# A transformer in float32 on one core: the first attention with weights turned on the host, stacks of 48 rows in two row blocks, half 1 written to scratch from GpSimd's queue, ones column first and one-row spreading products

### What is the reference?

```python
x = L0_attn_x                                  # (4, 256, 256)
sa, ca, ga, sb, cb, gb = (silu(c) @ wmod) split in six; ga, gb kept at least 0.25 away from 0
h = layernorm(x) * (1 + ca) + sa
q, k, v = ((h @ W.T).reshape(B, T, 16, 16).transpose(0, 2, 1, 3) for W in (Wq, Wk, Wv))
att = einsum('bhtd,bhsd->bhts', q, k) / sqrt(16) + causal_mask
z = einsum('bhts,bhsd->bhtd', softmax(att, axis=-1), v)
x = x + ga * (z.transpose(0, 2, 1, 3).reshape(B, T, D) @ Wo.T)
...                                            # 16 experts, top 4, and a shared one;
...                                            # two retention blocks with MLPs; a 2-of-4 sparse MLP
```

### Which lines change?

- The weights of q, k, v and of the output projection come in already turned; the transposes on TensorE and GpSimd's copy of the output weights go. The conditions come as one array and the small vectors as another, so that one transfer replaces several.
- A stack has 48 rows for a head, and two heads stand in one row block from partition 0, two in another from partition 64. The scratch holds three parts of every value, one of them written twice. GpSimd's two large fills become one fill of KS by VectorE. The products of the two row blocks are issued in turns.
- Half 1 is written to the scratch from GpSimd's queue; SyncE's queue waits for it only ahead of unit 5's row of maxima.
- The column of ones is the first of each head, so the denominators lie on rows 0, 32, 64 and 96. VectorE takes the reciprocal of the whole tile of weighted sums (128 x 256), and four products with one row each spread it; the products that gathered the denominators go.
- The order within a unit is another on each engine: VectorE takes the low part of the maxima last, ScalarE the high part of z ahead of that of the maxima, and TensorE spreads the reciprocals of unit u in unit u.

```diff
@@ -78,8 +78,8 @@
             return ctx.enter_context(nc.semaphore(name))
 
 
-        q_scr = nc.dram_tensor("q_scr", [2 * D, T], F32, kind="Internal").ap()
-        k_scr = nc.dram_tensor("k_scr", [2 * D, T], F32, kind="Internal").ap()
...
@@ -255,6 +255,21 @@
                 hi_, lo_ = (x.rearrange("p (k m j) -> p k m j", k=KC, m=4) for x in (hi_, lo_))
             return raw, hi_, lo_
 
+        def to_scratch(eng, h):
+
+            hs = slice(h * HALF, (h + 1) * HALF)
+            for j, scr in enumerate((q_scr, k_scr)):
+                v = scr.rearrange("(c q r) t -> c r q t", c=KC, r=3)
+                twice, once = ((0, 3, 2), 1) if j == 0 else ((0, 2, 1), 2)
+                eng.wait_ge(act_qk, 2 * h + j + 1)
+                for c in range(KC):
+                    src = QKH[:, 2 * j + c, :].bitcast(F32)
+                    eng.dma_start(v[c, slice(*twice), :, hs].rearrange("r q t -> q r t"),
+                                  src.unsqueeze(1).to_broadcast([P, 2, HALF])).then_inc(scr_w[h], 16)
+                eng.wait_ge(dve_qk, 2 * h + j + 1)
+                for c in range(KC):
+                    eng.dma_start(v[c, once, :, hs], QKL[:, 2 * j + c, :].bitcast(F32)).then_inc(scr_w[h], 16)
+
         block = ctx.enter_context(nc.Block())
 
         @block.sync
...
@@ -268,14 +283,12 @@
                 sp.dma_start(wmod[n][:, :, cols], a[f"L{n}_wmod"].rearrange("(k p) n -> p k n", p=P)[:, :, cols]).then_inc(done, 16)
 
             load_x(0)
-            with nc.allow_non_contiguous_dma(reason="conditioning vectors, feature-major"):
-                for n in range(2):
-                    for k in range(KC):
-                        sp.dma_start(cT[:, n, k, :], a[f"L{n}_c"][:, k * P:(k + 1) * P].rearrange("b p -> p b")).then_inc(ld_c, 16)
+            sp.dma_start(cT[:].rearrange("p n k b -> p (n k b)"), a["conditions"]).then_inc(ld_c, 16)
             load_wmod(0, slice(0, 2 * D), ld_wmod[0])
-            for w, name in enumerate(("Wq", "Wk", "Wv", "Wo")):
-                sp.dma_start(W0RAW[:, w], a[f"L0_attn_{name}"].rearrange("(k p) d -> p k d", p=P)).then_inc(ld_w0[w], 16)
+            for w in range(3):
+                sp.dma_start(W0RAW[:, w], a["turned_qkv"][w].rearrange("(k p) d -> p k d", p=P)).then_inc(ld_w0[w], 16)
             load_x(1)
+            sp.dma_start(WOP, a["turned_o"]).then_inc(ld_w0[3], 16)
             load_wmod(0, slice(2 * D, 6 * D), ld_wmod[1])
 
...
@@ -297,44 +310,28 @@
             for u in range(2):
                 load_shared(u)
 
-            def parts_to_scratch(scr, hd, src, part, h, j, done, n):
-
-                v = scr.rearrange("(c h r p) t -> c r h p t", c=KC, r=2, p=hd)
-                sp.wait_ge(done, n)
-                for c in range(KC):
-                    sp.dma_start(v[c, part, :, :, h * HALF:(h + 1) * HALF], src[:, 2 * j + c, :].bitcast(F32)).then_inc(scr_w, 16)
-
-            def stack(scr, hd, first, dst, heads, b, done):
-
-                v = scr.rearrange("(h r) t -> r h t", r=2 * hd)[:, heads, b * S:(b + 1) * S]
-                sp.dma_start(dst[first * hd:(first + 2) * hd].bitcast(F32), v).then_inc(done, 16)
-                r = 2 * hd * (1 - first)
-                sp.dma_start(dst[r:r + hd].bitcast(F32), v[0:hd]).then_inc(done, 16)
-
-            def to_scratch(h):
-                for j, scr in enumerate((q_scr, k_scr)):
-                    parts_to_scratch(scr, HD0, QKH, 0, h, j, act_qk, 2 * h + j + 1)
-                    parts_to_scratch(scr, HD0, QKL, 1, h, j, dve_qk, 2 * h + j + 1)
-
             def load_stack(u):
 
-                b, heads = u // 4, slice(4 * (u % 4), 4 * (u % 4) + 4)
+                b, quad = u // 4, u % 4
                 if u >= 4:
                     sp.wait_ge(pe_st, u - 3)
-                for first, scr, dst in ((0, q_scr, QS), (1, k_scr, KS)):
-                    stack(scr, HD0, first, dst[:, u % 4], heads, b, stk[u % 4])
-
-            to_scratch(0)
-            sp.wait_ge(scr_w, 16 * 8)
-            sp.wait_ge(consts, 9)
+                for scr, dst in ((q_scr, QS), (k_scr, KS)):
+                    v = scr.rearrange("(h r) t -> r h t", r=3 * HD0)
+                    for x in range(2):
+                        sp.dma_start(dst[64 * x:64 * x + 3 * HD0, u % 4].bitcast(F32),
+                                     v[:, 4 * quad + 2 * x:4 * quad + 2 * x + 2, b * S:(b + 1) * S]).then_inc(stk[u % 4], 16)
+
+            to_scratch(sp, 0)
+            sp.wait_ge(scr_w[0], 16 * 8)
+            sp.wait_ge(dve_ks, 1)
             for u in range(4):
                 load_stack(u)
-            to_scratch(1)
-            sp.wait_ge(scr_w, 16 * 16)
             for u in range(16):
-                for row, done, r0 in ((96, act_mh, 0), (97, dve_mr, 32)):
+                if u == 5:
+                    sp.wait_ge(scr_w[1], 16 * 8)
+                for row, done, r0 in ((48, act_mh, 0), (49, dve_mr, 32)):
                     sp.wait_ge(done, u + 1)
-                    sp.dma_start(QS[row:row + 1, u % 4].bitcast(F32), MRS[r0:r0 + 4, u % 2, :].bitcast(F32)).then_inc(mx_w[u % 2], 16)
+                    sp.dma_start(QS[row:row + 65:64, u % 4].bitcast(F32), MRS[r0:r0 + 4, u % 2, :].bitcast(F32)).then_inc(mx_w[u % 2], 16)
                 if 1 <= u < 13:
                     load_stack(u + 3)
...
@@ -429,20 +425,12 @@
                                pattern=[[0, 4], [-1, P]], channel_multiplier=1).then_inc(consts, 1)
             pool.affine_select(out=mask_st[:], in_=mask_st[:], compare_op=ALU.is_ge, fill=NEG, base=0,
                                pattern=[[0, 4], [1, P]], channel_multiplier=-1).then_inc(consts, 1)
-            pool.affine_select(out=seld[:], in_=seld[:], compare_op=ALU.not_equal, fill=1.0, base=-HD0,
-                               pattern=[[-32, 4], [0, 32]], channel_multiplier=1).then_inc(consts, 1)
+            pool.memset(one[:], 1.0).then_inc(consts, 1)
             pool.wait_ge(consts, 5)
             g.settle()
             pool.tensor_copy(identb[:], ident[:]).then_inc(consts, 1)
 
-            g.link(pool.memset(WOP, 0.0))
-            pool.wait_ge(ld_w0[3], 16)
-            pool.tensor_copy(WOP[:, :, :, 0:HD0], W0RAW[:, 3].rearrange("p k (x d) -> p k x d", d=HD0)).then_inc(pool_wo, 1)
-
-            pool.memset(QS[:].bitcast(F32), 0.0).then_inc(consts, 1)
-            g.link(pool.memset(KS[:].bitcast(F32), 0.0))
-            pool.memset(KS[96:98].bitcast(F32), -1.0).then_inc(consts, 2)
-            pool.wait_ge(consts, 9)
+            pool.wait_ge(consts, 6)
 
             def split(hi, lo, raw):
 
@@ -458,16 +446,12 @@
                     w = slice(UC * k, UC * (k + 1))
                     split(WFH[:, w], WFL[:, w], RAW[:, k % 2, 0:UC])
 
+            to_scratch(pool, 1)
             mixture(0)
 
             pool.dma_start(wmod[1], a["L1_wmod"].rearrange("(k p) n -> p k n", p=P)).then_inc(ld_wmod[2], 16)
             pool.dma_start(WR[:], a["L0_ffn_w_router"].rearrange("(k p) e -> p k e", p=P)).then_inc(ld_wr, 16)
-            with nc.allow_non_contiguous_dma(reason="small vectors, feature-major"):
-                for dst, name in ((lnG, "ln_gamma"), (lnB, "ln_beta")):
-                    pool.dma_start(dst[:], a[f"L1_attn_{name}"].rearrange("(c p) -> p c", p=P)).then_inc(ld_vec, 16)
-                for dst, name in ((gnG, "gn_gamma"), (gnB, "gn_beta"), (b1, "b1"), (b2, "b2")):
-                    for i in range(NL):
-                        pool.dma_start(dst[:, i, :], a[f"L1_attn_{name}"][i].rearrange("(c p) -> p c", p=P)).then_inc(ld_vec, 16)
+            pool.dma_start(vec[:], a["vectors"]).then_inc(ld_vec, 16)
 
             pool.wait_ge(dve_z, 16)
...
@@ -538,20 +522,21 @@
                 act.wait_ge(consts, 1)
                 for k in range(2):
                     t0 = TH * h + 2 * k
-                    ins = act.copy(V[:, t0:t0 + 2, :, 0:HD0], bank(4 + k).rearrange("p (t h d) -> p t h d", t=2, h=NH0))
+                    ins = act.copy(V[:, t0:t0 + 2, :, 1:], bank(4 + k).rearrange("p (t h d) -> p t h d", t=2, h=NH0))
                 ins.then_inc(act_v, 1)
 
+            for w in range(2):
+                weight_hi(w)
             act.wait_ge(dve_mod, 1)
             modulated_hi(0, CA, SA, 0, 1)
-            for w in range(3):
-                weight_hi(w, w)
+            weight_hi(2)
             qk_hi(0)
             modulated_hi(0, CA, SA, 1, 2)
             values(0)
             qk_hi(1)
             values(1)
-            weight_hi(3, 4)
-            weight_hi(4, 5)
+            for w in range(3, 5):
+                weight_hi(w)
 
             def maxima_hi(u):
...
@@ -573,21 +558,22 @@
 
             def z_hi(u):
                 b, q = u // 4, u % 4
+                if u == 8:
+                    act.wait_ge(scr_w[1], 16 * 8)
                 act.wait_ge(dve_zn, u + 1)
                 act.copy(ZH[b // 2][:, q, (b % 2) * S:(b % 2 + 1) * S], ZN[:, u % 2, :]).then_inc(act_zh, 1)
 
             for u in range(3):
                 maxima_hi(u)
```

(213 more changed lines are left out.)

4 lines of the change are left out of this document (removed).

### Where does the old version spend its time?

How to read it: one execution, slowest core, us unless ns; L and a number is a source line. 1 busy time by engine, 2 the same in 40 slices (tenths; PEclk the granted TensorE clock), 3 DMA queues, 4 the chain that set the end, 5 groups by cost and what they waited for, 6 DMA issues and landing times.

```text
span 728.6 us, 10122 instructions
## 1 busy us (share of the span) xinstructions
PE 623.8 (86%) x3652; PEld 505.1 (69%) x3665; DVE 470.2 (65%) x923; ACT 297.4 (41%) x492; POOL 80.2 (11%) x77
## 2 busy tenths in 40 slices
PE   4577879988489999999968976899899689978994
PEld 3466667757368888888857755788776578866873
DVE  6625365633768776767788776535657653588985
ACT  0431434541244221314435432556553265576443
POOL 6600160008400000000011000000000010000000
PEclk9695899998599999999989976899995679999999
DMA  8065583111001434434422200001200000010001
GB/s 245 16 162 141 125 185 87 48 35 55 0 2 52 140 98 119 117 99 131 105 108 68 70 14 0 30 16 44 87 30 31 0 1 1 0 58 0 1 1 58
DMA packets 44820, 46.98 MB, mean 64 GB/s; under 512 B 6613, under 2 KB 35941, under 8 KB 44649
## 3 DMA queue, kind: packets, MB, share of 16 engines
q1 hardware_dynamic: 44152, 44.80, 21.9%
q0 software_dynamic: 624, 1.61, 0.7%
HBM read 40.94 MB, written 5.32 MB: 63 GB/s over the span
## 4 chain that ended last, share of the span: by engine, by line
PE 68%; DVE 13%; ACT 6%; DMA 5%; issue 4%; SPq 3%; POOL 0%; ACTq 0%; DVEq 0%; POOLq 0%
PE PS L1767 10%; PE PS L1769 10%; PE PS L1768 10%; PE PS L1773 7%; PE PS L1777 6%; PE PS L1774 6%; PE PS L2169 4%; DMA k_scr<-QKL 2%; PE PS L2181 2%; SPq L305 2%; PE PS L2205 2%; PE PS L2108 1%; DMA QS<-MRS 1%; PE PS L2195 1%; PE PS L1869 1%
## 5 line engine op out<-in xcount | busy, mean ns | idle before, releaser
L1767 PE MATMUL PS<-HH,WFH 128*128 128x512 f32 x236 | 93.4, 396 | 0.0
L1768 PE MATMUL PS<-HL,WFH 128*128 128x512 f32 x236 | 92.7, 393 | 0.0
L1769 PE MATMUL PS<-HH,WFL 128*128 128x512 f32 x236 | 92.6, 392 | 0.0
L1773 PE MATMUL PS<-QKH,WFH 128*128 128x512 f32 x144 | 56.8, 395 | 5.4 <-ACT QKH L756 2.4
L1774 PE MATMUL PS<-QKH,WFL 128*128 128x512 f32 x144 | 56.4, 391 | 0.0
L493 POOL TENSOR_SCALAR pw<-mvh 128x4 f32<-128x4 f32 x12 | 5.2, 434 | 441.8 <-DVE mvh L1310 441.8
L1767 PEld LDWEIGHTS PS<-HH,WFH 128*128 128x128 f32 x236 | 45.0, 191 | 9.5
L1768 PEld LDWEIGHTS PS<-HL,WFH 128*128 128x128 f32 x236 | 44.9, 190 | 9.5
L1769 PEld LDWEIGHTS PS<-HH,WFL 128*128 128x128 f32 x236 | 44.7, 190 | 9.6
L1777 PE MATMUL PS<-QKL,WFH 128*128 128x512 f32 x144 | 45.3, 396 | 3.3 <-DVE QKL L1300 2.6
L1408 DVE TENSOR_TENSOR WT<-PS,DT 128x384 f32<-128x384 f32 x64 | 33.1, 552 | 20.3 <-PE PS L2169 14.6
(11 more groups left out here) (293 smaller groups left out, 1551.2 us busy)
## 6 DMA issues: line engine op xcount, KB each, us to landing
RES<-cw_scr SPq DMA_DIRECT2D x32, 256.0 KB, 3.3
RAW<-in_L_ffn_we SPq DMA_DIRECT2D x48, 128.0 KB, 2.2
RAW<-in_L_attn_W SPq DMA_DIRECT2D x16, 256.0 KB, 2.8
QS<-q_scr SPq DMA_DIRECT2D x16, 128.0 KB, 2.8
KS<-k_scr SPq DMA_DIRECT2D x16, 128.0 KB, 3.5
RAW<-in_L_ffn_ws SPq DMA_DIRECT2D x12, 128.0 KB, 6.0
DT<-in_L_wmod POOLq DMA_DIRECT2D x1, 1536.0 KB, 8.2
DT<-in_decay SPq DMA_DIRECT2D x1, 1536.0 KB, 6.6
```

The costliest lines, as they stand in the source:

```text
L1767: pe.matmul(dst, wh, xh, start=start, stop=False, skip_group_check=True)
L1768: pe.matmul(dst, wh, xl, start=False, stop=False, skip_group_check=True)
L1769: return pe.matmul(dst, wl, xh, start=False, stop=stop, skip_group_check=True)
L1773: pe.matmul(dst, wh, xh, start=start, stop=False, skip_group_check=True)
```

### What were the times without the change?

| | |
|---|---|
| time, median of 3 runs | 732.79 us (732.12 to 734.4) |
| the profiled execution, its own time | 730.39 us |
| its span | 728.6 us |
| TensorE busy, share of the span | 623.8 us, 86% |
| VectorE busy | 470.2 us, 65% |
| ScalarE busy | 297.4 us, 41% |
| GpSimd busy | 80.2 us, 11% |
| TensorE busy from 60 to 80 us, granted clock | 14.62 us, 0.50 |
| TensorE busy from 120 to 140 us, granted clock | 18.44 us, 1.00 |
| VectorE busy from 120 to 140 us | 13.12 us |
| moved from 40 to 60 us | 159 GB/s |
| half 0 of the scratch, 2 MB in 8 transfers, from first issue to last landing | 32.67 to 46.51 us |
| VectorE in a unit of the loop, from 118.83 us | maxima 0.68 and 1.21, low part of z 0.41, normalising 0.41, low part of the maxima 0.41 us |
| TensorE and ScalarE in the same unit | weighted sum 0.84, its copy 0.37 us |

### What was predicted before the run?

The prediction took waits in the first attention (VectorE, scratch copies, between engines) as the bound: 732.8 us, less 14 for an earlier loop, plus 8.5 for longer units, gives 727 us, range 712 to 736.

### Faster or slower?

Run time went up by 2.0%.

The changed kernel takes 746.6 us (745.2 to 748.3), against 732.45 us for the kernel before in the same session: 1.0196 times as long, 95% interval 1.0141 to 1.025. It is slower, by 14 us, and the interval lies wholly above 1. The forecast was 727 us, with a range of 712 to 736.

What follows compares the result with a forecast made beforehand.

Steps and rivals of the forecast that it cites:

- Two row blocks and the one-row products shorten TensorE, which does not end last here: First attention's loop: TensorE's work gets shorter but does not set a unit's length; no time was given to it.
- 8.5 forecast: Loop of the first attention: twelve units at 0.7 us more each lengthen it by 8.5 us.
- The loop begun 14 us earlier: Ahead of the first attention's 16 units: start and scratch savings, less 2 us, begin the loop 14 us earlier (10 to 18).
- as forecast (11 to 12): Kernel start: without GpSimd's fills and the turning of weights, the first projection ends some 11 to 12 us earlier.
- some 5 us more: Scratch writes before the loop: each half writes 3 MB instead of 2, some 5 us more at half 0's rate.
- the 10 forecast: Between stacks and first row of maxima: moving half 1's writes off that queue frees about 10 us.
- took off 2: Ahead of the loop: 2 us subtracted from the gain for work of GpSimd that moves later.
- The reciprocal of 256 columns, 1.5 to 2.1 us, taken as 1.7: VectorE in each unit: the reciprocal over 256 columns instead of 8, at 5 to 7.5 ns each, takes 1.7 us.
- A unit of 5.7 us, set by VectorE's order: Loop of the first attention: VectorE's work plus about 0.95 us idle makes a unit 5.7 us instead of 5.02.
- The strongest way to the other side: Half-1 writes slow the stacks, winning only 8 us; reciprocal 2.1 us, unit 6.1: 738 us. Slower by over 0.3%: 0.16.

### Why was the prediction wrong?

The changed kernel took 746.6 us, where the kernel before took 732.5 and 727 had been forecast. The main cause: from before the loop of the first attention to some 162 us, nearly its end, TensorE's clock stayed at 1.2 GHz, because its products had become thin, over 48 and 50 rows instead of 96 and 98, and over one row instead of 128. With the old stacks of 96 and 98 rows (and with them the single row block) put back the changed kernel took 723.1 us instead of 746.6, and one pass of the loop, a unit of one sequence and four heads, 5.65 us instead of 7.59; the clock was at 1.00 from 68 to 84 us and at 0.96 from 124 to 140 us, where it had been 0.50. With the rows halved alone the kernel before took 753.8 us instead of 734.7, and its clock from 124 to 140 us was 0.55 instead of 1.00. With one product over 128 rows in place of the four one-row products, and nothing else, the changed kernel took 728.7 us.

**"Two row blocks and the one-row products shorten TensorE, which does not end last here": this step failed.** The forecast had no term for the clock: it priced the loop as if TensorE kept the 1.00 that it had in the kernel before from 80 to 100 and from 120 to 160 us. That clock did not outlast the change of the products. In the changed kernel the chain of a unit is 7.59 us of TensorE alone at half clock, so TensorE does end last, and the loop takes 29.3 us more, against 8.5 forecast, which swallows the 14.2 us won ahead of it. Nor do two row blocks shorten TensorE: at the full clock, both with one spreading product over 128 rows, it was busy 12.69 us of 16 with them and 12.57 us without. Even the wide reciprocal, the term that had been taken for the price of the change, costs the unit nothing at half clock: with a copy in its place a unit took 7.60 us.

**The loop begun 14 us earlier: right in the sum, by luck in the terms.** The first exponential started at 60.19 us instead of 74.42, 14.2 us earlier. The first write to the scratch was issued 12.2 us earlier, as forecast (11 to 12). One short operation of VectorE had lasted 6.75 us beside GpSimd's two large fills, and took 0.17 us in the changed kernel. But the 3 MB of half 0 took 11.73 us, 2.1 us less than the 2 MB before, where "some 5 us more" was forecast (at the rate that the forecast names it would have been 6.9). With half 1 off SyncE's queue, the time from the landing of half 0 to the first row of maxima fell by 9.0 us, near the 10 forecast. Then 9.1 us were lost where the forecast took off 2: work of TensorE that had been done in the wait for half 1, scores of the first units and the modulation's products (6.62 us), now stood in the way, at a clock of 0.50. Two misses of about 7 us cancelled.

**The reciprocal of 256 columns, 1.5 to 2.1 us, taken as 1.7: right, and in part by luck.** It took 1.753 us; a copy of the same tile took 0.29. The two short reciprocals that the estimate rests on differ by 30 ns for 4 columns, 7.5 ns each, which is the upper end of the range; the 5 ns of its lower end stands in neither. The Trainium skill, "VectorE: DVE Perf Modes", in its section "First, the fixed hardware budget", says that the divide step of a reciprocal is run with a repeat count of 8; the trace, at 6.0 times the copy, goes the same way.

**A unit of 5.7 us, set by VectorE's order: right only at the full clock.** With the old stacks put back a unit took 5.65 us, its chain ran through the members that were forecast, and VectorE was idle for 1.00 us of it, where about 0.95 was forecast. That run's loop was 10.4 us longer than before (91.1 against 80.7), where 8.5 was forecast: 12 units at 0.63 are 7.6, and 1.5 more lie in the two units around one wait for a row of maxima (16.33 us against 14.86). Its 723.1 us lies in the forecast range of 712 to 736, though not by the forecast sum alone: in its trace the loop began 14.7 us earlier, took 10.4 us more, and what follows took 2.0 us less.

**The strongest way to the other side**, slow stacks and a dearer reciprocal, was not what happened. The clock was no rival at all in the forecast, though the kernel before showed the loop entered at 0.50 (60 to 78 us) and the clock rising only inside it, at 0.85 from 78 to 84 us and at 1.00 from 84 to 92 us.

Open: the run with the old stacks puts back the rows and the single row block at once, so what two row blocks do to the clock by themselves was not separated; the halved rows in the kernel before, with one block, show that they are not needed for the loss. Each kernel has one trace, and the executions of one kernel differ: without the reciprocal one in ten had the higher clock (712.9 us, the others 731.6 to 738.9). The changed program stands close to a point where the clock rises; what tips a single execution no run shows, nor whether the reciprocal has a share in it.

### What carries over to other kernels?

Treat the granted clock as a term of the sum: when a change makes TensorE's products thinner at the same count of columns, price the stretch at the half clock too. Rows of zeros add no columns to a product, and here they paid: with the stacks filled up to 96 and 98 rows by zeros the changed kernel took 723.1 us instead of 746.6. An engine that does not end last at 2.4 GHz may do so at 1.2, so look for the slack of each engine at both levels before calling a term free.

### What did the runs show of the hardware?

A busy TensorE is not enough for the full clock. It was busy 19.31 us of 20 at 0.50 with 48 and 50 rows, and 12.37 of 16 at 0.96 with 96 and 98 rows. In the kernel before, the same columns over half the rows, where the others held zeros, changed the clock from 124 to 140 us from 1.00 to 0.55, while TensorE's busy time rose from 14.78 to 16.00 us of 16. In that pair neither a lower busy share nor other values can be the reason; only the number of rows was changed. It is no strict rule: with 50 rows that same run was at 1.00 from 96 to 102 us, and the changed kernel was at 1.00 from 124 to 140 us with its spreading done by one product over 128 rows. The Trainium skill, "TensorE: Matmul & The Clock Gate", Part 1, says that "the default state is throttled, and activity releases the throttle", and puts a busy engine at 2.4 GHz. The traces agree with the sentence (the kernel before had 0.50 from 60 to 78 us and 1.00 from 84 to 92 us, after TensorE had been busy 5.84 us of 6) and differ from the table where products are thin (0.50 at 19.31 us busy of 20), and there the measurement decides.

GpSimd's two fills of 128 x 4096, 3.51 us each, ran from 11.64 to 18.60 us, and an operation of VectorE on 16 columns from 11.88 to 18.63 us. Without the fills, in the changed kernel, it took 0.17 us. That the fills held it up is read from these times; no run took out the fills alone.
